# Sorted graph edges: slot keys made once for all edges, and fetched from memory as finished pairs

### Which function is being tuned?

```python
edge_index = jnp.stack([src, dst])          # 100000 edges, dst ascending, 3125 nodes
x = _layernorm(x + _L0_gnn_ref(x, edge_index, ...))   # one GCN layer
x = _layernorm(x + _L1_gnn_ref(x, edge_index, ...))   # two SAGE layers
x = _layernorm(x + _L2_gnn_ref(x, edge_index, ...))   # four GRU layers
x = _layernorm(x + _L3_gnn_ref(x, ..., edge_index))   # two GCN layers
# inside each layer, for messages m:
agg = jax.ops.segment_sum(m[src], dst, num_segments=n)
```

### What does the change do?

All edges are loaded once at the start as pairs. ScalarE and VectorE make both keys of every edge from them: chunk number `ECH` of the source, the source's place within its chunk, and `NC * dst + chunk`. They are stored to a tensor in memory, `edge_keys`, with a tail of -5000 for slots past the end. A slot is then fetched by one indirect transfer that begins at its first edge, counted in elements; what remains in `keys_of` is one subtraction of the window's first key. The keys of the next group are made and turned in the middle of a group's fourth round, no longer before it.

```diff
+    keys_s = nc.dram_tensor("edge_keys", [EC + 2, 2 * P], F32, kind="Internal").ap()
 # SyncE
+            sp.dma_start(EDG.rearrange("p e h -> p (e h)"),
+                         edges_d[0:EC, :].rearrange("(p j) i -> p (j i)", p=EP)).then_inc(S["pairs_in"], 16)
             sp.dma_start(WPK, wpack_d).then_inc(S["wpack_in"], 16)
...
             sp.dma_start(XALL, x_d.rearrange("(c p) f -> p c f", p=P)).then_inc(S["x_in"], 16)
+            sp.wait_ge(S["nokey_ready"], 1)
+            sp.dma_start(keys_s[EC:EC + 2, :].rearrange("(a j) i -> a (j i)", a=1), NOKEY).then_inc(S["ekey_stored"], 16)
+            sp.wait_ge(S["ekey_ready"], 1)
+            sp.dma_start(keys_s[0:EC, :].rearrange("(p j) i -> p (j i)", p=EP),
+                         EKEY.rearrange("p e h -> p (e h)")).then_inc(S["ekey_stored"], 16)
 # GpSimd
-                for h, to in enumerate((EA, EB)):
-                    pool.indirect_dma_start(to, None, edges_d,
-                                            bass.IndirectOffsetOnAxis(ap=IDX[:, h:h + 1], axis=0)).then_inc(
-                                                S["gather_in"], 16)
+                pool.indirect_dma_start(EB, None, keys_s,
+                                        bass.IndirectOffsetOnAxis(ap=IDX, axis=1)).then_inc(S["gather_in"], 16)
+            pool.wait_ge(S["ekey_stored"], 32)
...
             with pool.Fori(0, groups) as g:
-                pool.wait_ge(S["keys_made"], g + 1)
+                pool.wait_ge(S["kr_mm"], g + 1)
 # VectorE, in the setup ahead of dve.wait_ge(S["first_mm"], 1)
+            dve.memset(NOKEY, -5000.0).then_inc(S["nokey_ready"], 1)
...
+            dve.wait_ge(S["chunks_ready"], 1)
+            dve.scalar_tensor_tensor(EKEY[:, :, 1], ECH, -float(P), EDG[:, :, 1], ALU.mult, ALU.add)
+            dve.scalar_tensor_tensor(EKEY[:, :, 0], EDG[:, :, 0], float(NC), ECH, ALU.mult, ALU.add).then_inc(S["ekey_ready"], 1)
             dve.wait_ge(S["first_mm"], 1)
 # VectorE, rows_of(g)
-                dve.tensor_copy(W5O, ps[6][:, 0:2])
-                dve.tensor_scalar(IDX, ps[6][:, 2:4], SBASE, float(EC), ALU.add, ALU.min).then_inc(S["idx_ready"], 1)
+                dve.tensor_scalar(CK, ps[6][:, 2:3], SBASE, float(EC), ALU.add, ALU.min).then_inc(S["ck_ready"], 1)
+                dve.tensor_scalar(WK, ps[6][:, 0:1], float(NC), None, ALU.mult).then_inc(S["wk_ready"], 1)
+                dve.wait_ge(S["ck_ready"], g + 1)
+                dve.scalar_tensor_tensor(IDX, CK, 2.0 * P, ps[6][:, 1:2], ALU.mult, ALU.add).then_inc(S["idx_ready"], 1)
...
-                dve.tensor_scalar(MSK, IOW[:, 0:P], W5O[:, 1:2], None, ALU.is_ge).then_inc(S["key_step"], 1)
 # VectorE, keys_of(g)
-                dve.wait_ge(S["gather_in"], 32 * (g + 1))
-                dve.copy_predicated(EB..., MSK..., EA...)
-                dve.tensor_scalar(E1, frm, 1.0 / P, -0.5 + 0.5 / P, ALU.mult, ALU.add)
-                dve.tensor_scalar(T1, to, W5O[:, 0:1], float(NC), ALU.subtract, ALU.mult).then_inc(S["key_step"], 1)
-                dve.tensor_scalar(E1, E1, ROUND, ROUND, ALU.add, ALU.subtract).then_inc(S["key_step"], 1)
-                dve.tensor_tensor(KN[:, 1, :], T1, E1, ALU.add)
-                dve.scalar_tensor_tensor(KN[:, 0, :], E1, -float(P), frm, ALU.mult, ALU.add).then_inc(S["keys_made"], 1)
+                dve.wait_ge(S["gather_in"], 16 * (g + 1))
+                dve.tensor_scalar(KN, two[:, :, 0], WK, None, ALU.subtract).then_inc(S["keys_made"], 1)
 # VectorE, the loop over groups
                 hot(g * GB + 2)
+                hot(g * GB + 3, 0, RB // 2)
                 keys_of(g + 1)
-                hot(g * GB + 3)
+                hot(g * GB + 3, RB // 2)
                 turned_of(g + 1)
 # TensorE, add_up(turn, turned=None)
                 for r in range(RB):
+                    if r == RB // 2 and turned is not None:
+                        turn_keys(turned)
...
-                turn_keys(g + 1)
-                add_up(g * GB + 3)
+                add_up(g * GB + 3, g + 1)
 # ScalarE, at the start
+            act.wait_ge(S["pairs_in"], 16)
+            act.activation(ECH, EDG[:, :, 1], ACT.Copy, scale=1.0 / P, bias=-0.5 + 0.5 / P).then_inc(S["chunk_step"], 1)
+            act.activation(ECH, ECH, ACT.Copy, bias=ROUND).then_inc(S["chunk_step"], 1)
+            act.activation(ECH, ECH, ACT.Copy, bias=-ROUND).then_inc(S["chunks_ready"], 1)
...
+            act.wait_ge(S["ekey_stored"], 32)
```

More of the change, by code:

```diff
@@ L133, in build @@
         CMP = at(18176, WT * GS, F16, WP).rearrange("p (t s) -> p t s", t=WT)
[L134 to L139, removed]
+        EB = at(20456, 2 * P)
+        two = EB.rearrange("p (e h) -> p e h", h=2)
+        KN = at(22956, P)
         KR = at(23956, 2 * 2 * GS, F16, P)
@@ L145, in build @@
         QDW = at(27664, 6, F16, WP)
-        W5O = at(27676, 2)
-        IDX = at(27684, 2, I32)
+        WK = at(27676, 1)
+        CK = at(27680, 1)
+        IDX = at(27684, 1, I32)
         SBASE = at(27692, 1)
@@ L192, in build @@
         CNT = pre(12124, WT, WP)
-        V3 = pre(12129, 3 * WT, WP).rearrange("p (k t) -> p k t", k=3)
+        V3 = pre(12129, 2 * WT, WP).rearrange("p (k t) -> p k t", k=2)
         XABS = pre(12160, NC * D, P)
         MI = pre(12144, WT, WP).bitcast(I32)
+        EDG = pre(15400, 2 * EJ * P, EP).bitcast(I32).rearrange("p (e h) -> p e h", h=2)
+        EKEY = pre(17400, 2 * EJ * P, EP).rearrange("p (e h) -> p e h", h=2)
+        ECH = pre(19400, EJ * P, EP)
+        NOKEY = pre(20400, 4 * P, 1)
         win = ctx.enter_context(nc.psum_tensor("windows", [128, 6 * 512], F32))
@@ L202, in build @@
         names = (
-            "edges_in wpack_in vectors_in x_in deg_in wc_kept rows_kept "
+            "edges_in pairs_in chunk_step chunks_ready nokey_ready ekey_ready ekey_stored wpack_in vectors_in x_in deg_in wc_kept rows_kept "
             "consts library iota_ready col_mm wc_mm wc_done rows_mm gate_pre gate_done rows_done setup_read "
@@ L211, in build @@
             "rounds_ready ends_ready "
-            "cmp_done tables_mm tables_read idx_ready gather_asked gather_in gather_seen key_step keys_made kr_mm kr_kept "
+            "cmp_done tables_mm tables_read idx_ready gather_asked gather_in keys_made wk_ready ck_ready kr_mm kr_kept "
             "hot_ready slots_done zeroed build_dve win_kept "
@@ L536, in _ @@
             step(dve.tensor_tensor(XB, XB, FF, ALU.subtract))
-            dve.tensor_scalar(V3[:, 0, :], FL[:, :, 0], -1.0, float(P), ALU.mult, ALU.add)
+            dve.tensor_scalar(V3[:, 0, :], FL[:, :, 0], -2.0, 2.0 * P, ALU.mult, ALU.add)
             dve.wait_ge(S["shift_mm"], 1)
@@ L553, in _ @@
             step(dve.tensor_copy(PRE, ps[4][0:WP, 0:WT]))
-            dve.tensor_tensor(V3[:, 1, :], FF, PRE, ALU.subtract)
-            step(dve.scalar_tensor_tensor(V3[:, 2, :], FF, 1.0, PRE, ALU.add, ALU.subtract), "first_ready")
+            step(dve.tensor_tensor(V3[:, 1, :], FF, PRE, ALU.subtract), "first_ready")
             def windows_of(g):
@@ L568, in rows_of @@
                 dve.wait_ge(S["tables_mm"], g + 1)
-                dve.tensor_copy(W5O, ps[6][:, 0:2])
-                dve.tensor_scalar(IDX, ps[6][:, 2:4], SBASE, float(EC), ALU.add, ALU.min).then_inc(S["idx_ready"], 1)
+                if not isinstance(g, int) or g > 0:
+                    dve.wait_ge(S["wk_ready"], g)
+                dve.tensor_scalar(CK, ps[6][:, 2:3], SBASE, float(EC), ALU.add, ALU.min).then_inc(S["ck_ready"], 1)
+                dve.tensor_scalar(WK, ps[6][:, 0:1], float(NC), None, ALU.mult).then_inc(S["wk_ready"], 1)
+                dve.wait_ge(S["ck_ready"], g + 1)
+                dve.scalar_tensor_tensor(IDX, CK, 2.0 * P, ps[6][:, 1:2], ALU.mult, ALU.add).then_inc(S["idx_ready"], 1)
                 dve.tensor_copy(TABW[:, bass.ds((g & 3) * (GB * TW), GB * TW)],
@@ L578, in keys_of @@
             def keys_of(g):
-                dve.wait_ge(S["gather_in"], 32 * (g + 1))
[L581 to L588, removed]
-                dve.tensor_scalar(E1, frm, 1.0 / P, -0.5 + 0.5 / P, ALU.mult, ALU.add)
-                dve.tensor_scalar(T1, to, W5O[:, 0:1], float(NC), ALU.subtract, ALU.mult).then_inc(S["key_step"], 1)
-                dve.wait_ge(S["key_step"], 4 * g + 3)
-                dve.tensor_scalar(E1, E1, ROUND, ROUND, ALU.add, ALU.subtract).then_inc(S["key_step"], 1)
-                dve.wait_ge(S["key_step"], 4 * g + 4)
+                dve.wait_ge(S["gather_in"], 16 * (g + 1))
+                dve.wait_ge(S["wk_ready"], g + 1)
                 if not isinstance(g, int) or g > 0:
                     dve.wait_ge(S["kr_mm"], g)
-                dve.tensor_tensor(KN[:, 1, :], T1, E1, ALU.add)
-                dve.scalar_tensor_tensor(KN[:, 0, :], E1, -float(P), frm, ALU.mult, ALU.add).then_inc(S["keys_made"], 1)
+                dve.tensor_scalar(KN, two[:, :, 0], WK, None, ALU.subtract).then_inc(S["keys_made"], 1)
             def turned_of(g):
@@ L610, in _ @@
             dve.wait_ge(S["delta_mm"], 1)
```

(26 more changed lines are left out.)

### What did one profiled run look like?

The page is one execution under the profiler, slowest core; times in us unless marked ns, Lnnn a source line. Parts: engine busy times, 40 slices in busy tenths (PEclk is TensorE's granted clock), DMA queues, the critical chain, the costliest instruction groups (busy, mean ns, idle before and its releaser), DMA issues.

```text
span 1089.9 us, 15069 instructions
## 1 busy us (share of the span) xinstructions
PE 944.1 (87%) x5426; PEld 568.1 (52%) x5427; DVE 560.4 (51%) x1368; ACT 301.0 (28%) x412; POOL 37.0 (3%) x47
## 2 busy tenths in 40 slices
PE   5565566555599999999999999999999999899995
PEld 4455555444356556556545544554555455356453
DVE  7699989766636623256422322332333257534454
ACT  1114667999011111112122211221221234200000
POOL 2111210110000000000000000000000000000000
PEclk9566655555799999999999999999999999999998
DMA  4100000000000000000100000000000000000001
GB/s 113 39 10 9 14 14 10 9 9 0 7 24 27 22 1 2 8 19 20 36 1 1 1 15 1 1 1 15 1 1 6 26 13 24 12 1 1 17 20 31
DMA packets 21353, 15.82 MB, mean 15 GB/s; under 512 B 1522, under 2 KB 20398, under 8 KB 21302
## 3 DMA queue, kind: packets, MB, share of 16 engines
q1 hardware_dynamic: 20118, 12.49, 4.1%
q0 software_dynamic: 1184, 2.62, 0.9%
HBM read 10.96 MB, written 3.99 MB: 14 GB/s over the span
## 4 chain that ended last, share of the span: by engine, by line
PE 75%; DVE 10%; issue 5%; DMA 4%; ACT 4%; POOL 0%; ACTq 0%; DVEq 0%; POOLq 0%; SPq 0%
PE windows L1029 51%; PE windows L986 5%; PE windows L1052 4%; DVE arena L640 4%; PE windows L1053 4%; PE windows L1060 2%; ACT counts L1148 2%; PE windows L1054 2%; PE windows L1055 2%; DMA arena<-in_edges,arena 2%; ACT windows L1154 1%; DMA out<-arena 1%; PE bank L1078 1%; PE windows L1063 1%; PE bank L1088 1%
## 5 line engine op out<-in xcount | busy, mean ns | idle before, releaser
L1029 PE MATMUL windows<-counts,arena 125*128 125x500 f16 (+1 forms) x3150 | 612.3, 353 | 5.6 <-DVE arena L736 5.6
L1029 PEld LDWEIGHTS windows<-counts,arena 125*128 125x128 f16 x3150 | 306.4, 97 | 288.6 <-issue 10.8
L986 PE MATMUL windows<-arena 125*128 125x125 f16 x1088 | 116.7, 290 | 85.4 <-DVE arena L640 55.1
L640 DVE TENSOR_TENSOR arena<-arena 125x2000 f16<-125x2000 f16 x136 | 155.9, 1196 | 27.2 <-PE windows L986 25.3
L986 PEld LDWEIGHTS windows<-arena 125*128 125x128 f16 x1088 | 100.5, 133 | 101.0 <-DVE arena L640 83.1
L1148 ACT ACTIVATE counts<-windows 126x1000 f32 (+1 forms) x78 | 79.0, 1013 | 74.9 <-PE windows L986 74.9
L735 DVE TENSOR_SCALAR arena<-bank 125x512 f16<-125x512 f32 (+1 forms) x21 | 13.3, 634 | 156.0 <-PE bank L1078 156.0
L1198 ACT ACTIVATE arena<-windows 128x500 f32<-128x500 f32 (+1 forms) x42 | 22.6, 537 | 209.7 <-PE windows L1055 129.3
L1154 ACT ACTIVATE windows<-arena 128x1000 f32<-128x1000 f32 x76 | 76.5, 1007 | 2.4
L779 DVE TENSOR_TENSOR arena<-windows,arena 125x512 f32<-125x512 f32 (+1 forms) x14 | 8.9, 634 | 86.8 <-PE windows L1063 86.8
L1052 PE MATMUL windows<-arena 128*128 128x500 f32 (+1 forms) x112 | 51.4, 539 | 1.8 <-DVE arena L806 1.6
(11 more groups left out here) (250 smaller groups left out, 722.4 us busy)
## 6 DMA issues: line engine op xcount, KB each, us to landing
arena<-in_x SPq DMA_DIRECT2D x1, 1562.5 KB
arena<-in_x SPq DMA_DIRECT2D x4, 250.0 KB
x<-arena SPq DMA_DIRECT2D x4, 250.0 KB
arena<-x SPq DMA_DIRECT2D x4, 250.0 KB
out<-arena SPq DMA_DIRECT2D x4, 250.0 KB
gate_weights<-counts SPq DMA_DIRECT2D x1, 768.0 KB, 3.6
arena<-gate_weights SPq DMA_DIRECT2D x4, 192.0 KB
arena<-in_whht SPq DMA_DIRECT2D x4, 192.0 KB
```

What stands on the lines that cost most here:

```text
L640: dve.tensor_tensor(LM[:, r, :, 0:P, :], IO2.rearrange("p (a n) k -> p a n k", a=1).broadcast_to([P, SB, P, 2]), key.rearrange("p (j a k) ...
L986: pe.matmul(to[i], LM[:, r, i // 2, :, i % 2], LM[:, r, SB // 2 + i // 2, 0:WC, i % 2], start=False, stop=False, skip_group_check=True).th ...
L1029: i = pe.matmul(agg, part[:, k, :], AT[:, k, o_:o_ + m], start=k == 0 and q == 0, stop=k == NC - 1 and q == len(pin) - 1)
```

### How fast was the old version?

| | before |
|---|---|
| time, median of 3 runs | 1090.76 us (1090.67 to 1091.73) |
| the profiled execution: its time, its span | 1091.72 us, 1089.9 us |
| TensorE / VectorE / ScalarE busy | 944.1 / 560.4 / 301.0 us |
| `hot` (VectorE, L640) | 136 operations, 155.9 us |
| `add_up` (TensorE, L986) | 1088 matmuls, 116.7 us |
| `keep` (L1148) and `clear` (L1154) on ScalarE | 78 and 76 operations, 79.0 and 76.5 us |
| indirect fetches of edges (L413) | 18 |
| first `hot` of the build, load of the degrees after it | at 52.62 us, at 274.49 us |
| aggregation matmuls (L1029) | 3150, 612.3 us |

### What happened to the run time?

The edit saved 1.1% of the run time.

The kernel after takes 1079.84 us (median of 4 runs, 1078.58 to 1080.77) beside 1091.24 us for the kernel before (4 runs, 1090.67 to 1092.26): 0.9894 of the time, 95% interval 0.9877 to 0.9911, so 11.4 us less. The forecast was 1078.8 us between 1074.5 and 1084.5.

The account below looks back on a forecast made before the run. The prediction took VectorE to pace the build's first five groups and ScalarE to be nearly full from the sixth. It summed 1090.8 - 13 (groups) - 1 (ScalarE's idle time) + 2 (setup) to 1078.8 us, between 1074.5 and 1084.5 us.

Parts of the forecast that it names:

- VectorE paces the first five groups, ScalarE the rest: Build: VectorE sets the 23.64 us group until, from the sixth, ScalarE is nearly full (21.21 of 23.50 us).
- Two one-hot operations ahead of the keys cover the wait: Build groups: two one-hot operations of 1.13 us each, put ahead of the keys, alone cover the 1.76 us wait.
- One fetch lands sooner: Build groups: one fetch in place of two should land sooner still; no separate size given.
- A saving of 2.6 us a group: First five groups: 1.76 + 1.3 = 3.0 us less, minus some 0.4 us of new steps; 13 us over five.
- The arithmetic: Key making in each group: of 1.60 us some 0.3 us stays for one subtraction, saving 1.3 us.
- The new steps in the row numbers: Each build group: new semaphore steps cost some 0.4 us.
- dropping the mask: Row numbers of each group: dropping the mask about cancels with the step added there.
- The setup costs 2 us: Setup: making the pairs' keys delays the path by about 1.2 us, plus up to 1 us of transfer sharing; counted 2 us.
- The delay of the path to the window starts: Setup: two operations of about 1.20 us against 1.56 us idle, with the memset, delay this path about 1.2 us.
- The further 1 us: Setup: load and store of the pairs share the transfer engines with the window-start path, up to 1 us more.
- About 1 us more from ScalarE's idle time: Build from the sixth group on: at most 1.5 us more from ScalarE's remaining idle time; 1 us in the sum.
- The strongest way to a slower end: Element-wise fetch or key store lands late: 4 us wait, 1.3 us more per group, about 1099 us; slower given 0.05.

### Why was the prediction right, and where its terms were off?

The main cause of the measured 11.4 us is that VectorE no longer stands still for 1.76 us in each of the first five groups of the build, waiting for the second fetch of edges: 8.8 us by the list of waits (a group is the work on 128 slots of 125 edges). The next term is the key arithmetic taken out of these groups, 1.39 us each or 7 us, of which new costs took most back (below). With the key making moved two one-hot operations later, and nothing else of the change, the kernel took 1081.48 us against 1092.01 us, 10.5 us less, and its groups fell from 23.64 to 21.78 us. With the keys made ahead and fetched by one transfer, but made ready in the old place, it took 1077.66 us, 14.3 us less, and its groups fell to 20.66 us. Each remedy removes the wait without the other. So what the keys made ahead bring depends on the order: some 2 us on top of the move (the intervals of the two times overlap), 14.3 us without it.

- **VectorE paces the first five groups, ScalarE the rest: right.** From the sixth row numbers to the last one-hot operation all five kernels that were run take between 89.34 and 89.93 us, however much VectorE has to do in them; ScalarE is busy 94 to 98% there, copying and zeroing windows. The time saved ahead of that is carried to the end unchanged: the lead of the kernel after is 11.3 us at the sixth group, 11.85 at the last one-hot operation.
- **Two one-hot operations ahead of the keys cover the wait: right.** The move alone took 1.86 us off a group, against a wait of 1.76. The Trainium skill, "DMA: Bandwidth & Descriptors", section "Rules for kernel authors", says to issue a DMA early, compute, and wait late. The trace of the move alone agrees: the fetches are the same two, the keys start 6.66 us after the one-hot operations begin (83.82 to 90.48), and the wait is gone.
- **One fetch lands sooner: right, and it made the move superfluous, which was missed.** Before, the keys started 7.06 us after the row numbers, when the wait for the second fetch was over (108.54 to 115.60). With one fetch and the keys made in the old place they start after 5.32 us (83.10 to 88.42) and there is no wait, and the groups last 20.66 us. The prediction counted the two remedies as one gain and did not ask what the move costs when one fetch is enough.
- **A saving of 2.6 us a group: measured 2.46, partly by luck.** Without the move it was 2.98, more than forecast. The wait gave 1.86. The arithmetic gave 1.39 (22.05 us a group with it put back on scratch memory, 20.66 without it and in the old place), predicted 1.3. The new steps in the row numbers cost 0.26 us, predicted 0.4: from the first of these operations to the next one-hot operation 1.11 us (83.75 to 84.86), before 0.85. (With the old mask put back it is 1.12 us, so dropping the mask gained nothing.) The term that was not there is a new wait. In the later place the transposes come two one-hot operations, 2.31 us, ahead of the copy that needs them, TensorE is late, and VectorE waits up to 0.83 us. It makes the five groups 105.91 us after, where they are 103.28 in the old place: 2.6 us given back. The list of waits shows 2.0 us of this, in three of the five groups; the rest are later starts of the copy, and of the one-hot operation behind it, that are too small to be listed.
- **The setup costs 2 us: mis-sized, 0.9 measured at the first one-hot operation, 1.0 at the first row numbers.** The delay of the path to the window starts was 1.09 us, predicted 1.2. The further 1 us, for transfer engines shared with the load and store of the pairs, came from no row. Only some 0.3 us showed: VectorE read the last window start 1.41 us later, behind a wait of 0.50 us for its fetch. No run shows whether sharing is the cause. About 0.5 us came back ahead of the first one-hot operation, most of it where TensorE now sums two values for every window in place of three (its result is read at 39.25 before and 40.16 after).
- **About 1 us more from ScalarE's idle time: 0.6 us** (89.93 to 89.34 us).

In sum: five groups 12.3 us less (118.21 to 105.91), 0.6 us less at the end, 1.0 us more ahead of the first row numbers, 11.9 us at the end of the build in the traces and 11.4 us in the medians. The forecast had 13, 1 and 2, so 12. That the totals agree so well is luck in part: the five groups would have given 14.9 us, 1.9 more than forecast, the unforeseen waits took 2.6 back, the setup was 1.0 cheaper and the end gave 0.4 less.

The strongest way to a slower end, a fetch or a store that lands late, did not occur: in no trace with the keys made ahead does VectorE wait in the build for the fetch of keys, and in the kernel after such a fetch lands 3.7 us after its issue (median of nine).

### What carries over to other kernels?

When an engine waits a fixed time for a transfer, first move the use behind work that is there already; here a move of a few lines took 10.5 us off without a byte of new data. Removing the cause of the wait was worth more, 14.3 us, because it also took work off the engine. When a change has two remedies for one wait, run each alone: together they can be slower than one; here the move brought the transposes nearer to the copy that needs them, and both together lost 2.6 us against one fetch alone in the five groups of the traces (2.2 us in the medians, whose intervals overlap). A saving on one engine ends where another engine takes over the pace, and the trace tells how many repetitions it is worth: five of the nine times that keys are made here.

### What did the runs show of the hardware?

Whether the later place of the keys cost anything depended mostly on TensorE's clock. Four stretches of the kernel after (length; busy time and (xinstructions) of TensorE, its weight loads, VectorE, ScalarE, GpSimd; TensorE's granted clock, DMA share, GB/s), around the transposes of two neighbouring groups:

```profile
88.00:92.00 4.00, 2.60 (x25) 2.33 (x23) 4.00 (x6) 3.37 (x4) 0.00 (x0) 0.50 0.02 8
92.00:95.00 3.00, 2.75 (x24) 2.72 (x25) 2.17 (x3) 0.69 (x1) 0.00 (x0) 0.50 0.00 0
...
109.00:113.00 4.00, 3.21 (x31) 2.93 (x29) 4.00 (x4) 2.94 (x3) 0.00 (x0) 0.61 0.12 32
113.50:116.00 2.50, 1.83 (x26) 1.68 (x26) 2.48 (x3) 1.74 (x3) 0.00 (x0) 1.00 0.00 0
```

and TensorE's and VectorE's timeline in them:

```profile
92.25 1.84 PE L994 MATMUL windows<-arena 125*128 125x125 f16 x16 [1.65 <-DVE arena L644]
93.89 0.52 PE L949 MATMUL bank<-arena 128*125 128x128 f32 x1
94.20 0.42 PE L950 MATMUL bank<-arena 128*125 128x128 f32 x1
...
113.86 1.09 PE L994 MATMUL windows<-arena 125*128 125x125 f16 x16 [1.66 <-DVE arena L644]
114.79 0.33 PE L949 MATMUL bank<-arena 128*125 128x128 f32 x1
114.96 0.27 PE L950 MATMUL bank<-arena 128*125 128x128 f32 x1
...
115.56 0.42 DVE L606 TENSOR_SCALAR arena<-bank 125x256 f32 x1
```

and the copy of the turned keys (L606) in the first, second and fifth group, the three that wait:

```profile
73.18 0.43 DVE L606 TENSOR_SCALAR arena<-bank 125x256 f32 x1 [0.83 <-PE bank L950]
94.86 0.43 DVE L606 TENSOR_SCALAR arena<-bank 125x256 f32 x1 [0.82 <-PE bank L950]
157.47 0.43 DVE L606 TENSOR_SCALAR arena<-bank 125x256 f32 x1 [0.33 <-PE bank L950]
```

At a granted clock of 0.50, the level of 1.2 GHz, 16 matmuls take 1.84 us and the transposes 0.52 and 0.42 us, and VectorE waits 0.82 us; at 1.00, the level of 2.4 GHz, they take 1.09, 0.33 and 0.27 us, and it does not wait. TensorE had been busy 2.60 of the 4 us ahead of the first and 3.21 of the 4 us ahead of the second, where the clock had begun to rise. In both groups TensorE begins the 16 matmuls equally long after VectorE begins the pair of one-hot operations (0.53 us, 91.72 to 92.25, and 0.52 us, 113.34 to 113.86), so its pace makes the difference.

The other three groups fit in the main: in the first the clock at the transposes is 0.50 and the wait 0.83 us, in the fourth it is 1.00 and no wait is listed. In the fifth it is 0.80 on average and the wait 0.33 us, but there TensorE also began 0.2 us later, held by ScalarE's zeroing of a window. The clock is not enough by itself. With the move alone, the fourth group had a granted clock of 0.51 and its 16 matmuls took 1.84 us too, but VectorE had 1.58 us of key arithmetic to do ahead of the pair; TensorE began 0.70 us before the pair (134.93 and 135.63), and nothing waited.

A hand-over that looks free in one group is not free in its neighbour, at the same work.
